# Routed expert kernel: totals of the second search moved, gaps re-divided, two small operations moved to VectorE

**Profile.** One profiled execution on the slowest core, in us unless ns is written; L12 is line 12 of the kernel. 1 busy time (PEld: TensorE's weight loads), 2 busy tenths in 40 slices (PEclk: granted clock), 3 DMA queues, 4 the chain that ended last, 5 costly groups with the idle time before them and its releaser, 6 DMA issues.

```text
span 319.5 us, 6756 instructions
## 1 busy us (share of the span) xinstructions
PE 288.3 (90%) x2112; PEld 249.5 (78%) x2112; DVE 236.2 (74%) x769; ACT 153.3 (48%) x282; POOL 201.6 (63%) x278
## 2 busy tenths in 40 slices
PE   7999998999999999999932699999999999998890
PEld 2989897999999999999921367787878787987890
DVE  0569999887888888878878857778787878438460
ACT  1257646345656455455642244353535353567620
POOL 8200334468888888888626336667787868769841
PEclk9999999999999999999975599999999999999996
DMA  7994003950000010000111501635565555543110
GB/s 252 360 376 162 3 0 130 367 195 36 33 33 33 33 65 34 33 33 36 66 66 25 175 0 47 212 115 203 158 189 172 179 182 188 176 136 95 48 57 28
DMA packets 21770, 37.78 MB, mean 118 GB/s; under 512 B 2417, under 2 KB 14961, under 8 KB 21361
## 3 DMA queue, kind: packets, MB, share of 16 engines
q1 hardware_dynamic: 19184, 31.15, 27.8%
q0 software_dynamic: 2560, 6.31, 6.6%
HBM read 31.16 MB, written 6.29 MB: 117 GB/s over the span
## 4 chain that ended last, share of the span: by engine, by line
PE 71%; DVE 13%; POOL 6%; issue 4%; DMA 2%; ACT 2%; SPq 0%; ACTq 0%; DVEq 0%; POOLq 0%
PE pair L1168 62%; PE pair L1244 4%; DVE cmpb L985 3%; PE pair L1218 2%; DMA wk_s<-wk_dram 2%; DVE pair L1018 2%; POOL w1p L507 2%; POOL out_dram L528 2%; PE pair L1407 1%; PE pair L1256 1%; DVE sm L843 1%; DVE ok L1005 1%; DVE wneg L764 1%; POOL yT L513 1%; POOL G L497 1%
## 5 line engine op out<-in xcount | busy, mean ns | idle before, releaser
L1168 PE MATMUL pair<-yT,w1p 128*128 128x256 f32 x384 | 53.4, 288 | 2.2 <-POOL yT L513 1.8
L1168 PEld LDWEIGHTS pair<-yT,w1p 128*128 128x128 f32 x384 | 47.7, 188 | 4.5 <-issue 2.0
L1168 PE MATMUL pair<-Bm,pT 128*128 (+1 forms) x384 | 49.3, 283 | 0.2 <-ACT pT L602 0.2
L1168 PE MATMUL pair<-Am,xTp 128*128 (+1 forms) x192 | 48.9, 403 | 0.0
L1168 PE MATMUL pair<-w2s,hT 128*128 128x256 f32 x192 | 48.6, 390 | 0.0
L1168 PEld LDWEIGHTS pair<-Bm,pT 128*128 128x128 f32 x384 | 46.1, 188 | 0.4 <-issue 0.4
L507 POOL TENSOR_TENSOR w1p<-w1s,w1p 128x512 fp32r<-128x512 f32 x32 | 39.9, 1272 | 5.4 <-ACT w1p L668 5.3
L1168 PEld LDWEIGHTS pair<-Am,xTp 128*128 128x128 f32 x192 | 34.9, 188 | 7.3
L274 POOL TENSOR_TENSOR pr<-pr,rs 128x1024 f32<-128x1024 f32 (+1 forms) x16 | 31.2, 1950 | 14.1 <-DVE rs L850 12.7
L1168 PEld LDWEIGHTS pair<-w2s,hT 128*128 128x128 f32 x192 | 33.8, 191 | 3.1
L713 ACT ACTIVATE hT<-pair,b1s 128x256 f32<-128x256 f32 x48 | 20.2, 471 | 26.2 <-PE pair L1168 26.2
(11 more groups left out here) (154 smaller groups left out, 598.6 us busy)
## 6 DMA issues: line engine op xcount, KB each, us to landing
w1s<-w_dram SPq DMA_DIRECT2D x8, 1024.0 KB, 4.9
w2s<-w_dram SPq DMA_DIRECT2D x8, 1024.0 KB, 7.8
rows_scratch<-row SPq DMA_DIRECT2D x16, 256.0 KB, 2.0
xs<-x_dram SPq DMA_DIRECT2D x1, 2048.0 KB, 15.9
xTs<-xT_dram SPq DMA_DIRECT2D x1, 2048.0 KB, 17.7
wk_s<-wk_dram SPq DMA_DIRECT2D x1, 1024.0 KB, 6.1
wv_s<-wv_dram SPq DMA_DIRECT2D x1, 1024.0 KB, 8.3
wqT_s<-wqT_dram SPq DMA_DIRECT2D x2, 512.0 KB, 9.8
```

What stands on the lines that cost most here:

```text
L1168: return nc.tensor.matmul(out_, l, r, start=start, stop=stop)
```

**Timings so far.**

| what | value |
|---|---|
| time, median of three runs | 320.41 us (319.77 to 320.56) |
| the profiled execution, its own time | 321.31 us |
| its span | 319.5 us |
| PE busy, share of the span | 90% |
| DVE, POOL, ACT busy | 74%, 63%, 48% |
| chain that ended last: PE, DVE, POOL | 71%, 13%, 6% |
| PE busy and granted clock, 160 to 165 us | 2.12 of 5 us, 0.94 |
| 165 to 170 us | 0.78 of 5 us, 0.50 |
| 175 to 180 us | 2.13 of 5 us, 0.50 |
| 180 to 185 us | 5.00 of 5 us, 0.51 |
| 185 to 190 us | 4.22 of 5 us, 1.00 |
| 220 to 240 us | 19.48 of 20 us, 1.00 |
| 300 to 319 us | 11.63 of 19 us, 0.88 |

**Reference program.**

```python
x = x + cross_attention(layernorm(x), ctx)          # 16 heads of 64, 2 x 1024 rows of 256, heads mixed before and after softmax
norm   = layer_norm(x, ln_g, ln_b)                  # 2048 rows
scores = norm @ centroids.T                         # 8 experts
taken = jnp.zeros((T,), dtype=bool)
for e in range(E):                                  # balanced assignment, one expert after the other
    s = jnp.where(taken, -jnp.inf, scores[:, e])
    _, idx = jax.lax.top_k(s, C)                    # C = 256 rows for each expert
    taken = taken.at[idx].set(True)
h = gelu(layer_norm(x[idx]) @ w1[e] + b1[e])        # 256 -> 1024
x[idx] = x[idx] + h @ w2[e] + b2[e]                 # 1024 -> 256
```

**Change tried.** The diff does five things. The totals of rounds 6 and 7 of the second search stand ahead of the first expert's up product, and both its row transposes behind round 5. Pieces of products are divided anew among the gaps 0 to 9 for the first six experts. The first piece of each up product multiplies the rounded rows before it waits for the rests. The two variance constants of the second layer norm are made by VectorE, no longer GpSimd. A candidate is made by one tensor-tensor operation on bits prepared (`turn`) while the count is summed. There is also more busy work in slots 0 and 1, and the first final addition of an expert moves into `select`.

```diff
+            def norm_variances(t, v):
+                var = mv2[:, v, 1:2]
+                wait(dve, s_mv2, t + 1)
+                nc.vector.tensor_scalar(sc[:, v, 0:1], var, EPS, None, ALU.add).then_inc(s_ve2, 1)
+                nc.vector.tensor_scalar(sc[:, v, 1:2], var, 1.0 + EPS, EPS * EPS, ALU.mult, ALU.add).then_inc(s_ve2, 1)
...
-            def keep(k, r):
-                nc.vector.tensor_scalar(state(k, A_BITS + r % 2), before(k, r), digit(k, r), None,
+            def turn(k, r):
+                nc.vector.tensor_tensor(state(k, A_BITS + r % 2), state(k, A_CAND), ics[:, ROUNDS + r:ROUNDS + r + 1],
                                         ALU.bitwise_xor).then_inc(r_bits, 1)
...
-                nc.vector.tensor_scalar(state(k, A_CAND), ics[:, r + 1:r + 2], before(k, r), digit(k, r),
-                                        ALU.bitwise_xor, ALU.bitwise_xor).then_inc(r_cand, 1)
+                if r == 0:
+                    nc.vector.tensor_scalar(state(k, A_CAND), ics[:, 1:2], state(k, A_NEG), digit(k, r),
+                                            ALU.bitwise_xor, ALU.bitwise_xor).then_inc(r_cand, 1)
+                else:
+                    nc.vector.tensor_tensor(state(k, A_CAND), state(k, A_BITS + r % 2), digit(k, r),
+                                            ALU.bitwise_xor).then_inc(r_cand, 1)
...
                     nc.vector.tensor_tensor(Mpre, S[:, k + 1, :], pen, ALU.add).then_inc(r_mpre, 1)
+                if searches(k) and k >= 2:
+                    final(k - 2, 0)
...
-                    if r == 5 and 0 <= k - 2 < E:
+                    if r == 5 and 0 <= k - 2 < E and not searches(k):
                         final(k - 2, 0)
...
+            keep_busy(2 * BUSY)
             pe.wait_ge(s_sc, T)
-            pe.wait_ge(r_init, 3)
...
+                to = bank[1 + g % 2][:, q * CAP:(q + 1) * CAP]
+                if f == 0:
+                    for c in range(CC):
+                        pe.wait_ge(e_yT, 4 * e + 2 * c + 2)
+                        for i in range(2):
+                            mm(to, w1p[:, i, v, c, 0:P], yT[:, 0, v, c, :], c == 0 and i == 0, False)
+                    for c in range(CC):
+                        pe.wait_ge(e_yl, CC * e + c + 1)
+                        mm(to, w1p[:, 0, v, c, 0:P], yT[:, 1, v, c, :], False, c == CC - 1)
+                    return
...
-            UP_FIRST = ({7: (0, 2), 8: (2, 4), 9: (4, 6)}, {8: (0, 2), 9: (2, 4)})
-            UP_REST = ({0: (6, 8)}, {0: (4, 6), 1: (6, 8)})
-            DOWN = ({1: (0, 2), 2: (2, 4), 3: (4, 7), 4: (7, 9), 5: (9, 12), 6: (12, 14), 7: (14, 16)},
-                    {2: (0, 3), 3: (3, 6), 4: (6, 9), 5: (9, 12), 6: (12, 14), 7: (14, 16)})
+            UP_FIRST = {2: {8: (0, 1), 9: (1, 2)}, 4: {8: (0, 2), 9: (2, 4)}}
+            UP_REST = {2: {0: (2, 4), 1: (4, 6), 2: (6, 8)}, 4: {0: (4, 6), 1: (6, 8)}}
+            DOWN = {2: {3: (0, 3), 4: (3, 6), 5: (6, 8), 6: (8, 10), 7: (10, 13), 8: (13, 16)},
+                    4: {2: (0, 3), 3: (3, 6), 4: (6, 9), 5: (9, 12), 6: (12, 14), 7: (14, 16)}}
+            UP_LATE = {9: (0, 2)}
...
             first_totals()
             spread_scores(0)
+            keep_busy(5)
...
                     if k == 1 and r == 1:
                         tokens(u)
+                        keep_busy(1)
                         spread(u)
                     if searches(k) and not (k == 0 and r < DIRECT):
                         total(k, r)
-                    if 0 <= u < E:
+                    if u == 0 and r == 5:
+                        rows(u, 0)
+                        rows(u, 1)
+                    if 0 < u < E:
                         at = 3 if u == E - 1 else 4
                         if r in (at, at + 1):
                             rows(u, r - at)
-                    if k == 1 and 2 <= r <= 6:
-                        keep_busy()
+                    if k == 0 and r >= DIRECT or k == 1 and r != 5:
+                        keep_busy(1 if k == 1 and r == 0 else BUSY)
...
                 if searches(k + 1):
+                    if k == 0:
+                        keep_busy(2)
                     spread_scores(k + 1)
+                    if k == 0:
+                        keep_busy()
```

More of the change, by code:

```diff
@@ L43 @@
 V_ONE, V_PEN, V_MPRE, V_SLT, V_SLOT, V_SHL = 64, 96, 112, 128, 144, 160
-A_TOT, A_RANK, A_CAND, A_BITS, A_NEG, A_SHI = 256, 288, 336, 338, 340, 342
+A_TOT, A_RANK, A_CAND, A_BITS, A_NEG = 256, 288, 336, 338, 340
 def build(nc, x, xT, ctxT, wqT, wk, wv, wo, wth1, wth2T, centT, gb, w1, b1, w2, b2, consts, iconsts, digits, out):
@@ L65, in build @@
         cst = sb("cst", [P, C_END])
-        ics = sb("ics", [P, ROUNDS + 1], i32)
+        ics = sb("ics", [P, 2 * ROUNDS], i32)
         oh_b = sb("oh_b", [P, NT], bf16)
@@ L121, in build @@
         acc = sb("acc", [P, 2])
+        shi = sb("shi", [P, DIRECT], i32)
         GE = sb("GE", [P, 2 * T], bf16)
@@ L176, in build @@
         s_pv, s_x1, s_bn2, s_mv2 = sem("attn_made"), sem("x1_made"), sem("x1_stats"), sem("x1_mean_var")
+        s_ve2 = sem("x1_var_eps")
         s_ln, s_yn, s_res = sem("ln_steps"), sem("yn_made"), sem("residual_made")
@@ L226, in first_part @@
         def first_part(e):
-            return 6 if e == 0 else 4
+            return 2 if e < SPLIT else 4
         def searches(k):
@@ L256, in build @@
         W1_PARTS = 4
+        SPLIT = E - 2
         def is_last(t):
@@ L430, in second_norm @@
                 col = [sc[:, v, n:n + 1] for n in range(7)]
-                m, var = mv2[:, v, 0:1], mv2[:, v, 1:2]
-                wait(pool, s_mv2, t + 1)
+                m = mv2[:, v, 0:1]
+                wait(pool, s_ve2, 2 * t + 2)
                 wait(pool, s_yn, t - 1)
@@ L435, in second_norm @@
                 wait_alone(pool, s_res, t - 1)
[L436 to L439, removed]
+                n = 3 * t
                 nc.gpsimd.tensor_tensor(sc[:, v, 2:4], sc[:, v, 0:2], mhalf[:, 0:2], ALU.pow).then_inc(s_ln, 1)
-                wait_alone(pool, s_ln, n + 3)
+                wait_alone(pool, s_ln, n + 1)
                 nc.gpsimd.tensor_scalar(sc[:, v, 4:6], sc[:, v, 2:4], m, -1.0, ALU.mult, ALU.mult).then_inc(s_ln, 1)
@@ L604, in store_rows @@
             def store_rows(t, v):
-                wait(act, s_ln, 5 * t + 4)
+                wait(act, s_ln, 3 * t + 2)
                 wait(act, s_x1, t + 1)
@@ L610, in store_rows @@
                                      bias=sc[:, v, 5:6]).then_inc(s_yn, 1)
-                wait(act, s_ln, 5 * t + 5)
+                wait(act, s_ln, 3 * t + 3)
                 nc.scalar.activation(row[:, v, C:], x1[:, v, :], ACT.Identity, scale=sc[:, v, 6:7],
@@ L822, in score @@
             def score(t, v):
-                wait(dve, s_ln, 5 * t + 3)
+                wait(dve, s_ln, 3 * t + 1)
                 wait(dve, s_scp, t + 1)
@@ L836, in x1_variance @@
                 wait(dve, s_bn2, t + 1)
-                wait_alone(dve, s_ln, 5 * (t - 1))
+                wait_alone(dve, s_ln, 3 * (t - 1))
                 nc.vector.bn_aggr(mv2[:, v, :], bst2[:, v, :]).then_inc(s_mv2, 1)
+            def norm_variances(t, v):
[3 more added lines that the diff above has]
+                nc.vector.tensor_scalar(sc[:, v, 1:2], var, 1.0 + EPS, EPS * EPS, ALU.mult, ALU.add).then_inc(s_ve2, 1)
             def probs_sum(t, v):
@@ L883, in attn @@
                     probs_rest(t, par(t, u, 2), 1)
+                t = s - 3
+                if live(t):
+                    norm_variances(t, par(t, u, 3))
                 t = s
@@ L923, in _ @@
             x1_variance(z, z % 2)
+            norm_variances(z, z % 2)
             probs_sum(x, x % 2)
@@ L935, in _ @@
             x1_variance(y, y % 2)
+            norm_variances(y, y % 2)
             count_bytes(z - 1)
@@ L940, in _ @@
             x1_variance(x, x % 2)
+            norm_variances(x, x % 2)
             score(y, y % 2)
@@ L962, in first_two @@
                 dve.wait_ge(r_firstj, 1)
-                nc.vector.tensor_copy(state(0, A_SHI + 1), acc[:, 1:2]).then_inc(r_firsts, 1)
+                nc.vector.tensor_copy(shi[:, 1:2], acc[:, 1:2]).then_inc(r_firsts, 1)
                 nc.vector.tensor_scalar(state(0, A_NEG), ok1[:, FIRST // 2:FIRST // 2 + 1], 0.0, -1.0, ALU.is_ge,
@@ L966, in first_two @@
                 dve.wait_ge(r_firsts, 2)
-                nc.vector.tensor_scalar(state(0, A_CAND), ics[:, DIRECT:DIRECT + 1], state(0, A_NEG), state(0, A_SHI + 1),
+                nc.vector.tensor_scalar(state(0, A_CAND), ics[:, DIRECT:DIRECT + 1], state(0, A_NEG), shi[:, 1:2],
                                         ALU.bitwise_xor, ALU.bitwise_xor).then_inc(r_cand, 1)
-            def first_bits():
-                nc.vector.tensor_scalar(state(0, A_BITS + 1), state(0, A_NEG), state(0, A_SHI + 1), None,
-                                        ALU.bitwise_xor).then_inc(r_bits, 1)
             def compare(k, r):
@@ L988, in digit @@
             def digit(k, r):
```

(47 more changed lines are left out.)

**After the run.** Change in run time: -2.3%.

The changed kernel takes 312.87 us (median of four runs, 312.71 to 313.19), against 320.09 us for the kernel before (four runs now, three in the table of before). The ratio is 0.9769, with a 95% interval of 0.9752 to 0.9786: 2.3% faster. The profiled executions are 319.5 us (before) and 310.9 us (after) long, 8.6 us apart. Most of that is a late start: its first product on the context starts at 7.51 us, behind a wait for the transfer of `wk`, the changed kernel's at 6.66 us.

The account below looks back on a forecast made before the run. VectorE's two searches and the first gather set the pace to 187.6 us, then TensorE, nearly always busy to about 284. Savings 0.4 + 1.0 + 0.3 + 1.0 + 0.8 + 1.0 + 0.3 = 4.8 us gave 315.6 us, range 313.3 to 318.8.

Parts of the forecast that it names:

- Slots 3 to 6: Later expert slots: TensorE idles about 0.35 us of 16, most of it goes; 0.25 in four slots, 1.0 us.
- The last list of tokens: End of the expert stage: the prediction has no term for a gain at this list.
- First expert and slot 2: Earlier row transpose and up product, less the second search's last totals: 1.0 us; slot 2's idle TensorE time: 0.8 us.
- the second search's share of the 1.0 for rounds: Early rounds of the second search: faster candidate, about 0.12 us less each, within 1.0 us for both searches.
- Variance constants: Ahead of the first search: two one-column VectorE operations, about 0.2 us, replace GpSimd's 0.19 + 0.35 and handovers; 0.4 saved.
- First search: Candidate by tensor-tensor operation, 0.17 us for 0.29: about 0.12 us less in each of six rounds.
- Clock: In the two searches: busy work keeps 2.4 GHz instead of 1.2, which shortens small matmuls; 0.3 us.
- The rival that feared the low clock: Searches stay at 1.2 GHz, three busy matmuls outlast a round, down products stall: near 322.5 us; slower given 0.06.
- Last expert: Last expert of the expert stage: its early start may give 0.3 us.

**Why the prediction was wrong.**

Main cause: the change is worth 7.2 us (8.6 between the profiled executions, of which 0.9 is a late start of the one before), and the largest part, 3.4 us, comes from four slots of the expert stage, slots 3 to 6, each of which went from 16.15 to 15.30 us. With the old division of pieces put back alone for experts 1 to 7 the slot took 15.86 us and the kernel 317.81, with the old slower candidate alone 15.66 and 316.22, with both 15.98 and 318.29. The slots are those of the profiled executions; with the old division alone that one took 316.31 us, and the other three 1.4 to 2.7 us more for reasons that no trace shows.

- **Slots 3 to 6, forecast 1.0 us, measured 3.4 (4 x 0.85): the step that failed.** The forecast said that a gain there is at most TensorE's idle time, 0.35 us of 16. Idle time in the rows undercounts a gap that runs dry (its work is over before the next total may start), because the last matmul's length covers the first part of the wait. In each slot a gap with two down pieces (0.94 us of work at the pace of a full gap) lasted 1.31 us, with 0.17 printed as idle, and the gap behind the token list, with three, 1.76 us for 1.42, with 0.18 printed: the forecast's 0.35 us are these two, and the gaps lost 0.71. Nor do nearly all gaps hold over 1.5 us of work, as the forecast had it: in the changed slot six of ten last 1.18 to 1.47 us. The Trainium skill, "TensorE: Matmul & The Clock Gate", Part 2, says that the drain of one matmul overlaps the filling of the next in a stream and that an isolated one cannot hide it; the trace agrees, as four matmuls read 1.11 us where the next total starts 1.28 us after them (235.10 and 236.38 us, before), and 1.03 where it starts 0.90 us after them (226.04 and 226.94 us, after). The slot's parts depend on one another. The shorter round gives 0.12 us with the old division (15.98 to 15.86) and 0.36 with the new one (15.66 to 15.30): under the old one it saves 0.36 in three gaps too, but brings the first up pieces 0.24 us too early for their rests (that gap lasts 1.84 us for 1.60). The division gives 0.32 with the slower candidate and 0.56 with the faster. Together they give 0.68 us; the 0.17 that are left lie in the gap of the first up pieces (1.81 us before, 1.60 with both put back) and fit the rounded rows first, which was not run alone. The fourth of these slots is read from its rank products, 16.15 us after the slot before it in one kernel and 15.30 in the other.
- **The last list of tokens, forecast nothing, measured 1.2 us.** The forecast saw that work moved into later slots but not where it ends. Three down pieces of expert 5 now stand behind the last token list. The chain from that list to the end goes through ScalarE, the gather and GpSimd, so they lie in TensorE's spare time. With expert 5 alone divided as before, the list came 1.24 us later after the last spread, and the kernel took 314.88 us. That is 2.0 us more than the changed kernel; its profiled execution was 1.5 us longer, 0.4 of it a later start, and what the medians differ by beyond that is open.
- **First expert and slot 2, forecast 1.0 + 0.8 us and the second search's share of the 1.0 for rounds; measured 2.6.** From the second spread to the fourth it is 32.73 us before and 28.56 after; of these 4.2 us 1.6 are two up pieces (0.8 us each) that are only done later. The parts that the forecast named are there: both row transposes follow each other at once, and the first up piece starts 11.11 us after the second spread for 12.07. But the sum was near partly by luck. Counted by pieces done, the first expert's slot gains 0.8 us, less than was forecast, and slot 2 gains 1.8, over twice its 0.8, which had been read from printed idle time as in the later slots. With the old order for the first expert alone VectorE stood still for 2.59 us behind up pieces and the kernel took 316.43 us, part of which that mixture makes itself.
- **Variance constants, forecast 0.4 us saved; measured about 0.3 us lost.** Behind the last score product 0.45 us are saved, as forecast: the two operations overlap and are over in 0.24 us. But the forecast put the attention tiles ahead of it at nothing, and from the second product on the context to the last score product the changed kernel takes 151.14 us for 150.36: 0.03 us more in each of twelve steady tiles (7.14 for 7.11) and 0.29 in the one behind them. The move of the two operations to VectorE is all that the diff changes there, and it was not run alone. The first spread is 0.53 us earlier only because the profiled execution of before had started 0.86 us late.
- **First search, forecast 0.12 us in each of six rounds, 0.7 us; measured 0.81 between the first two spreads.** With the slower candidate put back alone it takes 0.72 us longer. So the price was right, but I counted the shorter round only in the first two searches. In the slots, where some gaps are one round long, it is worth more: with the slower candidate alone the kernel took 316.22 us, 3.3 us more of span.
- **Clock, forecast 0.3 us; measured 0.1 or less.** It did stay at 2.4 GHz. But without the added busy matmuls it was at 1.2 GHz from 165 to 180 us and the kernel took 313.52 us, within the uncertainty of 312.87; the stretch from the first to the third spread was 0.08 us longer. TensorE's part of a round is one small matmul, 0.21 us for 0.20 in the chain. The rival that feared the low clock would have been wrong as well (its 322.5 us was given without a sum).
- **Last expert, forecast 0.3 us, measured 0.1.** The up product now waits until both rests are made; from GpSimd's first rest to the end of the last up product it is 6.92 us for 7.02.

Measured, by place: -0.3 + 0.8 + 2.6 + 3.4 + 1.2 = 7.7 us, and 0.9 of late start, are the 8.6 us between the profiled executions.

**What to carry to other kernels.**

Where one engine works in order between the steps of another's loop, measure a gap from start to start and compare it with the work in it at the pace of a full gap; do not add up printed idle time. Give each gap more work than one round of the loop takes; what a shorter round is worth depends on that division, so price the two together. Before adding up places of two profiles, compare when each one's first work starts, and price a moved operation in the loop that it lands in as well as on the path that it leaves. Ask of each piece that moves later whether it crosses the point from which the end no longer depends on its engine: there it costs nothing.

**What was not expected of the hardware.**

- A stretch of 15 us at half the clock cost the two searches less than 0.1 us here, because in most rounds only one small matmul lay on the path: 0.21 us at 1.2 GHz, 0.20 at 2.4 GHz. The clock itself follows activity. Without the added matmuls TensorE was busy 2.42 of the 5 us from 160 to 165 and the clock was at 0.50 from 165 to 180; with them it was busy 4.20 there and stayed at 1.00, and it went on at 1.00 with 3.4 to 3.7 us busy of each 5. The Trainium skill, "TensorE: Matmul & The Clock Gate", Part 1, names these two levels and says the gate goes by how busy the array has lately been; both traces agree.
- On one column, the VectorE operation that reads two per-partition scalars took 0.28 to 0.29 us, and the tensor-tensor operation on the same column 0.17.
- Matmuls can wait inside a group with no idle time shown: twelve matmuls read 1.86 us where those in the middle had to wait for the second rest, and 1.66 us where it came as late (0.5 us after their start) but was used last.
